# Unrolling the first feed-forward stage and giving it the first attention's preparation

## What was changed

Functions `first_ffn` and `layer_norm` replace `ffn0("f1", first=True)`, with all eight groups written out in place of a loop. The layer norm's normalisation goes from VectorE to ScalarE (as `Identity` with scale and bias). The loads of `x` and the blanking of the slots move into this stage (the former first block is gone), `x` in five pieces. The stage also does the attention's layer norm: the statistics of a group right after its rows are added, the rest three iterations later. `wide_constants` holds the attention's weights and bias table; its steps run inside this stage, mostly on GpSimd, with parts on ScalarE and the DMA queue. The preparation stage is gone from `wide_attention`, whose main part is unchanged. `ffn0` stays for the second feed-forward stage.

```diff
@@ the layer norm, its parts
+            def newton(dve, h):
...
+                nc.vector.scalar_tensor_tensor(shift[:, T], mv[:, T, 0], -1.0, rstd[:, T], ALU.mult,
+                                               ALU.mult).then_inc(r_ok, 1)
+
+            def normalise(act, g):
+                act.wait_ge(r_ok, 5 * (piece(g) + 1))
+                if g >= slots_of_rows:
+                    act.wait_ge(tp_ok, g + 1 - slots_of_rows)
+                for j in range(4):
+                    t = 4 * g + j
+                    n = nc.scalar.activation(rows(g, j), x[:, t, :], ACT.Identity, bias=shift[:, t:t + 1],
+                                             scale=rstd[:, t:t + 1])
+                n.then_inc(xn_ok, 1)
@@ the first feed-forward stage
+            CUTS1, CUTS2 = (0, 4, 8, 16, 24, 32), (0, 8, 16, 24, 32)
+            LOADS = (0, 4, 8, 16, 24, 32)
...
+                    @block.gpsimd
+                    def _(pool):
...
+                        before.power(pool, 0)
+                        before.power(pool, 1)
+                        before.power(pool, 2)
+                        prep.rows_left(pool)
+                        before.power(pool, 3)
+                        nc.gpsimd.memset(blank[:], 0.0).then_inc(made, 1)
...
+                        prep.rows_table(pool)
+                        before.power(pool, 4)
...
+                        prep.scale_query(pool)
+                        after.power(pool, 0)
+                        prep.low(pool, 0)
+                        added(0)
+                        added(1)
+                        after.power(pool, 1)
+                        prep.low(pool, 1)
+                        prep.low(pool, 2)
+                        added(2)
+                        added(3)
+                        after.power(pool, 2)
+                        prep.mask(pool)
+                        added(4)
+                        added(5)
+                        after.power(pool, 3)
+                        added(6)
+                        added(7)
...
+                    @block.tensor
...
+                        for g in range(GROUPS):
+                            up(g)
+                            if g > 0:
+                                down(g - 1)
+                            if g + 2 < GROUPS:
+                                before.turn(pe, g + 2)
+                            if g >= 3:
+                                after.turn(pe, g - 3)
+                        down(GROUPS - 1)
+                        for g in range(GROUPS - 3, GROUPS):
+                            after.turn(pe, g)
...
+                    @block.scalar
...
+                        for g in range(GROUPS + 4):
+                            if g >= 4:
+                                after.high(act, g - 4)
+                            if 3 <= g < GROUPS + 3:
+                                after.normalise(act, g - 3)
+                            if g + 3 < GROUPS:
+                                before.normalise(act, g + 3)
+                            if g < GROUPS:
+                                silu(g)
+                            if g == 1:
+                                prep.left(act)
+                            if 2 <= g < 5:
+                                prep.high(act, g - 2)
+                            if g + 2 < GROUPS:
+                                before.high(act, g + 2)
...
+                    @block.vector
...
+                        def add(g):
+                            dve.wait_ge(down_ok, g + 1)
+                            rows = x[:, g * 4:g * 4 + 4, :]
+                            nc.vector.scalar_tensor_tensor(rows, po[:].rearrange("p (j c) -> p j c", j=4), 0.5, rows,
+                                                           ALU.mult, ALU.add).then_inc(x_ok, 1)
+                            dve.wait_ge(x_ok, g + 1)
+                            after.stats(dve, 4 * g, 4 * g + 4)
+                            if g % 2 == 1:
+                                after.start(dve, g // 2)
...
+                        for g in range(GROUPS + 4):
+                            if g >= 4:
+                                after.low(dve, g - 4)
+                            if g in (3, 5, 7, 9):
+                                after.newton(dve, (g - 3) // 2)
+                            if g in (1, 3):
+                                before.newton(dve, (g - 1) // 2 + 3)
+                            if g < GROUPS:
+                                gated(g)
+                            if g in (0, 2):
+                                read(g // 2 + 3)
+                            if g + 2 < GROUPS:
+                                before.low(dve, g + 2)
+                            if 1 <= g <= GROUPS:
+                                add(g - 1)
@@ the attention's constants, run inside the stage above
+                def rows_left(pool):
+                    pool.wait_ge(r_in, 32)
+                    nc.gpsimd.tensor_copy(rows[:], tab[:, :, 0:1].broadcast_to([P, H, BAND])).then_inc(rows_ok, 1)
...
+                def scale_query(pool):
+                    pool.wait_ge(q_in, 16)
+                    nc.gpsimd.tensor_scalar(w_sb[:, 0, :], w_sb[:, 0, :], scale, None, ALU.mult).then_inc(q_ok, 1)
...
+                def high(act, i):
+                    act.wait_ge((q_ok, k_in, v_in)[i], (1, 16, 16)[i])
+                    nc.scalar.activation(Wh[:, i, :], w_sb[:, i, :], ACT.Copy).then_inc(hi_ok, 1)
...
+                def low(pool, i):
+                    pool.wait_ge(hi_ok, i + 1)
+                    nc.gpsimd.tensor_tensor(Wl[:, i, :], w_sb[:, i, :], Wh[:, i, :].bitcast(F), ALU.subtract).then_inc(lo_ok, 1)
@@ the program
-        ffn0("f1", first=True)
-        wide_attention("a0", D0, 1.0 / 8.0, wq, wk, wv, wp, bp, table)
+        with ExitStack() as ctx:
+            consts = wide_constants(ctx, "a0", D0, 1.0 / 8.0, wq, wk, wv, wp, bp, table)
+            first_ffn("f1", consts)
+            wide_attention("a0", D0, consts)
         ffn0("f2")
```

More of the change, by code:

```diff
@@ L88, in program @@
         blank = sbuf(top, "blank", [P, ST, ROW])
[L89 to L112, removed]
+        (blanked,) = sems(top, "top", "blanked")
         def norm_parts(ctx, tag, keep=None, pieces=2, loads=None):
@@ L203, in norm_parts, with layer_norm, piece, stats @@
             return parts
-        def ffn0(tag, first=False):
-            with ExitStack() as ctx:
-                ln = norm_parts(ctx, f"{tag}n", pieces=4, loads=loaded if first else None)
+        def layer_norm(ctx, tag, cuts, bank, rows, slots_of_rows):
+            st = sbuf(ctx, f"{tag}st", [P, TILES, 6])
+            mv = sbuf(ctx, f"{tag}mv", [P, TILES, 2])
+            ve, rs, t1, rstd, shift = (sbuf(ctx, f"{tag}{n}", [P, TILES]) for n in ("ve", "rs", "t1", "rstd", "shift"))
+            stat_ok, ve_ok, rs_ok, r_ok, xn_ok, tp_ok, hi_ok, lo_ok = sems(
+                ctx, tag, "stat_ok", "ve_ok", "rs_ok", "r_ok", "xn_ok", "tp_ok", "hi_ok", "lo_ok")
+            def piece(g):
+                return next(h for h in range(len(cuts) - 1) if cuts[h + 1] > 4 * g)
+            def stats(dve, first, end):
+                for t in range(first, end):
+                    nc.vector.bn_stats(st[:, t, :], x[:, t, :]).then_inc(stat_ok, 1)
+            def start(dve, h):
+                a, b = cuts[h], cuts[h + 1]
+                dve.wait_ge(stat_ok, a + b)
+                for t in range(a, b):
+                    nc.vector.bn_aggr(mv[:, t, :], st[:, t, :]).then_inc(stat_ok, 1)
+                dve.wait_ge(stat_ok, 2 * b)
+                nc.vector.tensor_scalar(ve[:, a:b], mv[:, a:b, 1], EPS, None, ALU.add).then_inc(ve_ok, 1)
+            def power(pool, h):
+                T = slice(cuts[h], cuts[h + 1])
+                pool.wait_ge(ve_ok, h + 1)
+                nc.gpsimd.tensor_tensor(rs[:, T], ve[:, T], half[:, T], ALU.pow).then_inc(rs_ok, 1)
+            def newton(dve, h):
+                T = slice(cuts[h], cuts[h + 1])
+                dve.wait_ge(rs_ok, h + 1)
+                nc.vector.tensor_tensor(t1[:, T], rs[:, T], rs[:, T], ALU.mult).then_inc(r_ok, 1)
+                dve.wait_ge(r_ok, 5 * h + 1)
+                nc.vector.tensor_tensor(t1[:, T], t1[:, T], ve[:, T], ALU.mult).then_inc(r_ok, 1)
+                dve.wait_ge(r_ok, 5 * h + 2)
+                nc.vector.tensor_scalar(t1[:, T], t1[:, T], -0.5, 1.5, ALU.mult, ALU.add).then_inc(r_ok, 1)
+                dve.wait_ge(r_ok, 5 * h + 3)
+                nc.vector.tensor_tensor(rstd[:, T], rs[:, T], t1[:, T], ALU.mult).then_inc(r_ok, 1)
+                dve.wait_ge(r_ok, 5 * h + 4)
+                nc.vector.scalar_tensor_tensor(shift[:, T], mv[:, T, 0], -1.0, rstd[:, T], ALU.mult,
[9 more added lines that the diff above has]
+                n.then_inc(xn_ok, 1)
+            def turn(pe, g):
+                pe.wait_ge(xn_ok, g + 1)
+                before = [h for h in range(g) if bank(h) is bank(g)]
+                if before:
```

(99 more changed lines are left out.)

127 lines of the change are left out of this document (added).

## The computation

```python
x = L0_attn_x                                   # 8 x 512 tokens of 128 values
x = x + 0.5 * _L0_ffn_ref(_layernorm(x), w_gate, w_up, w_down)
x = x + _L0_attn_ref(_layernorm(x), Wq, Wk, Wv, Wp, bp, rel_table)
x = x + 0.5 * _L0_ffn_ref(_layernorm(x), w_gate, w_up, w_down)
x = x + 0.5 * _L1_ffn_ref(_layernorm(x), ...)   # mixture of 8 experts, top 2
x = x + _L1_attn_ref(_layernorm(x), ...)
x = x + 0.5 * _L1_ffn_ref(_layernorm(x), ...)

def _L0_ffn_ref(x, w_gate, w_up, w_down):       # int32 weights times 1/127, 384 hidden values
    h = silu(x @ wg.T) * (x @ wu.T)
    return h @ wd.T

def _L0_attn_ref(x, Wq, Wk, Wv, Wp, bp, rel_table):  # 16 heads of 64
    idx = clip(pos[None, :] - pos[:, None] + 16, 0, 32)
    scores = q @ k.T / 8 + transpose(rel_table[idx], (2, 0, 1))   # causal mask, softmax
    return concat_heads(softmax(scores) @ v) @ Wp + bp
```

## Baseline

| what | value |
|---|---|
| time, median of 3 runs (lowest to highest) | 1926.73 us (1926.67 to 1928.15) |
| the profiled execution's own time | 1923.69 us |
| its span | 1922.0 us |
| PE busy | 1509.9 us, 79% |
| DVE busy | 1293.5 us, 67% |
| ACT busy | 1030.5 us, 54% |
| POOL busy | 659.0 us, 34% |

### Its profile

How to read it: one execution, slowest core, us unless ns; L and a number is a source line. 1 busy time by engine, 2 the same in 40 slices (tenths; PEclk the granted TensorE clock), 3 DMA queues, 4 the chain that set the end, 5 groups by cost and what they waited for, 6 DMA issues and landing times. The chain is left out here.

```text
span 1922.0 us, 32078 instructions
## 1 busy us (share of the span) xinstructions
PE 1509.9 (79%) x10754; PEld 1114.0 (58%) x10754; DVE 1293.5 (67%) x5272; ACT 1030.5 (54%) x2452; POOL 659.0 (34%) x779
## 2 busy tenths in 40 slices
PE   6649999999999999876416951799999999641595
PEld 5526676676767667565316940566666666431595
DVE  6567777777777777564733538688888888574352
ACT  2317767767676676521102410698988898510241
POOL 1035545455454555410563641000000000046465
PEclk9859999999999999988657985699999999955798
DMA  8220000000000000001012531000000000101252
GB/s 183 74 65 1 1 2 1 1 1 2 1 1 2 1 1 1 1 13 44 30 53 70 118 47 30 1 1 1 2 2 1 2 1 1 45 26 53 68 121 29
DMA packets 75632, 52.86 MB, mean 28 GB/s; under 512 B 6408, under 2 KB 69642, under 8 KB 75472
## 3 DMA queue, kind: packets, MB, share of 16 engines
q1 hardware_dynamic: 59856, 40.62, 7.6%
q0 software_dynamic: 15616, 10.23, 3.8%
HBM read 28.25 MB, written 26.26 MB: 28 GB/s over the span
## 5 line engine op out<-in xcount | busy, mean ns | idle before, releaser
L539 POOL TENSOR_TENSOR a0prob<-a0prob,a0inv 128x512 f32<-128x512 f32 (+3 forms) x512 | 349.9, 720 | 331.4 <-DVE a0inv L743 331.4
L687 ACT ACTIVATE a0prob<-a0prob,a0nm 128x512 f32<-128x512 f32 (+3 forms) x512 | 281.7, 553 | 34.8 <-DVE a0nm L736 34.7
L1138 ACT ACTIVATE a1prob<-a1prob,a1nm 128x256 f32<-128x256 f32 (+3 forms) x512 | 248.9, 553 | 5.6 <-DVE a1nm L1224 5.6
L1224 DVE CUSTOM_DVE_ANT_0 a1prob<-a1ps,a1bias 128x512 f32<-128x512 f32 (+3 forms) x512 | 229.8, 486 | 24.3 <-issue 24.2
L736 DVE CUSTOM_DVE_ANT_0 a0prob<-a0ps,a0bias 128x512 f32<-128x512 f32 (+3 forms) x512 | 231.2, 482 | 1.4 <-issue 1.0
L994 PE MATMUL a1pt<-ident,a1prob 128*128 128x128 f32 x1280 | 188.3, 282 | 27.8 <-DVE a1PT L1233 19.3
L581 PE MATMUL a0pt<-ident,a0prob 128*128 128x128 f32 x1280 | 180.6, 280 | 5.8 <-POOL a0prob L539 5.1
L994 PEld LDWEIGHTS a1pt<-ident,a1prob 128*128 128x128 f32 x1280 | 142.9, 142 | 72.5 <-DVE a1PT L1233 26.7
L581 PEld LDWEIGHTS a0pt<-ident,a0prob 128*128 128x128 f32 x1280 | 140.6, 141 | 49.3 <-POOL a0prob L539 18.5
L1361 POOL MEMSET m2wg<- 128x128 f32 x1 | 0.2, 204 | 475.3 <-POOLq L72 475.3
L589 PE MATMUL a0pm<-a0PT,a0V 128*64 128x512 f32 (+3 forms) x1024 | 157.9, 445 | 0.0
(11 more groups left out here) (371 smaller groups left out, 3479.5 us busy)
## 6 DMA issues: line engine op xcount, KB each, us to landing
m1w<-in_W SPq DMA_DIRECT2D x24, 256.0 KB, 3.7
m2w<-in_W SPq DMA_DIRECT2D x24, 256.0 KB, 3.7
slots<-blank SPq DMA_DIRECT2D x16, 330.0 KB, 8.0
m1in<-slots SPq DMA_DIRECT2D x8, 330.0 KB, 3.6
m2in<-slots SPq DMA_DIRECT2D x8, 330.0 KB, 3.5
skew<-a0rows SPq DMA_DIRECT2D x1, 2056.0 KB, 9.8
x<-in_x SPq DMA_DIRECT2D x4, 512.0 KB, 6.1
a0bias<-skew SPq DMA_DIRECT2D x1, 2048.0 KB, 8.4
```

What stands on the lines that cost most here:

```text
L539: c = nc.gpsimd.tensor_tensor(s, s, inv[n % 2][a][:, i:i + 1].broadcast_to([P, (i + 1) * P]), ALU.mult)
L687: nc.scalar.activation(s, s, ACT.Exp, bias=negmax[n % 2][a][:, i:i + 1], scale=-1.0, accum_out=total[n % 2][a][:, i:i + 1]).then_inc(exp_o ...
L1138: nc.scalar.activation(s, s, ACT.Exp, bias=negmax[n % 2][a][:, i:i + 1], scale=-1.0).then_inc(exp_ok, 1)
L1224: nc.vector.tensor_tensor_reduce(out=prob[n % 2][a][:, START[i]:START[i] + w], in0=bank[:, at:at + w], in1=bias[:, n % G4 * G4 + a, S - w: ...
```

## On the chip

Run time went up by 1.5%.

The changed kernel takes 1955.05 us (median of 4 runs, 1953.83 to 1955.69) against 1926.7 us before: the ratio is 1.015, with a 95% interval of 1.0132 to 1.0167. It is slower by 28 us, where 27 us less was forecast. The profiled execution took 1955.69 us with a span of 1953.9 us, 31.9 us above the span of before; of these, 3 us are there because the profiled execution of the kernel before, at 1923.69 us, was that much under its median.

What follows compares the result with a forecast made beforehand. TensorE was taken to bound the first feed-forward stage, VectorE the preparation behind it. Removing the preparation saves 35 us, less 3 for transposes and 5 for stalls: 27 us less, 1900 us, range 1888 to 1911 us.

Steps and rivals of the forecast that it cites:

- What the stage's removal gives: Between the last feed-forward add and the attention's first matmul: 47.3 us shrink to a 12 us tail, 35 us less.
- The attention would begin at the low clock, in a tail that leaves TensorE idle: At the attention's start: low clock as before, TensorE idle in the tail; a high clock would save some 5 us more.
- At most a microsecond or two earlier: At the start of the feed-forward stage: the first matmul comes at most a microsecond or two earlier.
- 3 us for the attention's transposes on TensorE: Inside the feed-forward stage: TensorE also gets the attention's 32 transposes, estimated to give back 3 us.
- 5 us for stalls inside the stage: Inside the feed-forward stage: GpSimd's new work delays its powers and slows small VectorE operations, giving back 5 us.
- powers of the layer norm that wait in GpSimd's queue behind its new work: In GpSimd's queue: new work ahead of the powers delays Newton steps and ScalarE's normalising; part of the 5 us.
- VectorE's small operations slowed beside it: On VectorE beside GpSimd's work: a small operation takes 1.24 us instead of 0.16 us; part of the 5 us.
- The prediction's way to a slower kernel: All nine Newton steps meet GpSimd's work, VectorE loses some 45 us, kernel near 1933 us; chance of slower 0.04.

## Afterwards

### Why the prediction was wrong

The prediction was that the kernel would take 1900 us, 27 us less; it takes 1955.05 us, 28 us more. The times within the stage below are those of the profiled executions.

- **What the stage's removal gives: right in kind and nearly in size.** The forecast was that of the 47.3 us between the last add of the feed-forward stage and the attention's first matmul some 12 would stay. 14.65 us stayed, so 32.6 us were gained where 35 were forecast.
- **The attention would begin at the low clock, in a tail that leaves TensorE idle: right.** The granted clock is 0.50 (1.2 GHz) from 150 to 160 us, where TensorE was busy 3.57 us; the attention's first matmul started at 158.10 us.
- **"At most a microsecond or two earlier" at the start: wrong, 2.5 us later.** The first gate matmul went from 15.96 to 18.42 us, since VectorE takes the feed-forward weights before its first Newton step and the second group's normalising ends only at 17.6 us, its transposes standing ahead of that matmul in TensorE's queue.
- **3 us for the attention's transposes on TensorE: about right.** 24 of the 32 fall within the stage, at 0.36 to 0.43 us for each four, some 2.4 us.
- **5 us for stalls inside the stage: this is the step that failed.** From the first gate matmul to the last add the stage went from 62.9 to 125.0 us, 62 us more, where 8 more were forecast with the transposes. TensorE's idle time in it grew from 3.6 to 49.6 us and its busy time from 59.4 to 75.5 us. Nearly all of the idle time is eight waits, 48.9 us in all, for the gate product (VectorE's product of silu and up) that frees its two pairs of PSUM banks; before the change these waits came to 1.3 us.

**The main cause** is the order of issue. In every second iteration, VectorE's gate product stands behind a Newton step, and ScalarE's silu behind a normalising, whose statistics were made only at the end of the iteration before. The waits of these four iterations come to 38.5 of the 48.9 us. In the longer of them the whole chain of add, statistics, GpSimd's power, Newton step, normalising and silu runs while TensorE stands with full banks; in group 5 it stood from 97.1 to 107.57 us, behind an add that began at 95.20 us. With only the order changed, silu and gate product first, and every operation on its old engine, the waits fell from 48.9 to 21.4 us and the time from 1955 to 1928.4 us (ratio to before 1.0006, 0.9997 to 1.0016): the whole slowdown is gone. At most 5.7 of these 27.5 us can come from VectorE's small operations, which in the new order met less of GpSimd's work. I had compared the engines' busy times, found slack on each, and took the slack for room. It was room only for work that is ready when its turn comes, and I didn't follow the order in which the queues take it, though the diff shows it: the Newton step of a pair is called in the iteration right after the pair's last add.

The second cause is what GpSimd got to do. The prediction had named two ways, powers of the layer norm that wait in GpSimd's queue behind its new work, and VectorE's small operations slowed beside it, and put both within the 5 us. The first did not happen: ahead of each of the nine powers GpSimd stood idle for 2.4 to 18.2 us until VectorE's statistics were there. The second did, and cost 11.5 us by the durations. A third was not named: ScalarE's high part of the query weights waited for GpSimd's scaling of them, and held up the high part of `XT` by 5.6 us in group 3, within the longest wait, 15.9 us. With the copies, the scale of the query weights and the subtractions put back on VectorE and ScalarE, and nothing else, the time is 1940.8 us, some 14.5 us less by the ratios; with GpSimd only made to wait for four of the Newton steps it is 1948.3 us, 7 us less. The prediction's way to a slower kernel, 1933 us by all nine Newton steps slowed, was this second one. It exists, but it is the smaller part, and the measured time lies beyond it: four of the nine Newton steps met a long operation of GpSimd, with five operations of 1.96 to 3.55 us instead of 0.17.

The clock adds to both and is a consequence. The mean granted clock in the stage was 1.00 before and 0.81 after; where TensorE had stood for 10.47 us, its next matmuls followed one another at 0.43 us instead of 0.23, and a group's down product took 3.90 us where one at the full clock took 2.84. Of the 16 us that TensorE was busy more, the transposes are some 2.4 us. The rest is what I take for the low clock, an estimate: behind each of the five longest waits (5.35 to 15.89 us) six matmuls followed at 0.43 us, 1.2 us more, and the down products behind four of them took 3.13 to 4.12 us, 3.9 us more together, which makes some 10 of the 13.6 us. The Trainium skill ("TensorE: Matmul & The Clock Gate", What's actually happening) says that the array's clock falls to half after idleness and returns with activity; the stretch from 150 to 160 us, at 0.50 with 3.57 us busy, agrees, and so do the matmuls behind the wait of 10.47 us, which came at 0.23 us again from 115.14 us.

With silu and gate product first, and the copies, the scale and the subtractions back on VectorE and ScalarE, the kernel takes 1921.4 us (ratio 0.9964), and with the normalising back on VectorE as well 1911.7 us (ratio 0.9917, 0.9901 to 0.9934), with 10.7 us of waits. So the idea of the change holds, worth 15 us when nothing that can't be ready stands in front of what TensorE waits for. Against the sum of the prediction, the first gate matmul of that kernel comes 2.3 us later than before, its stage takes 81.3 us where 62.9 + 8 = 70.9 us were forecast, and its tail 14.3 us instead of 12. What makes the stage 10 us longer than forecast stays open: VectorE and TensorE are equally busy in it (69 of 83 us), and no run takes these apart.

### What to carry to other kernels

Slack of an engine, as a share of busy time, is no promise that work fits in: go through each in-order queue and ask of every operation put ahead of another whether its input is ready by then. Put first what frees the banks of the engine that bounds the stage, and give anything with a chain over several engines a lag that covers the latest member of its batch, not the first. When work moves to an idle engine, look for what waits behind it there, and for what runs beside it.

### What the runs showed of the hardware that I had not expected

A small VectorE operation beside a long one of GpSimd doesn't become slower by a factor; it ends when the other ends. An operation of 128x8 elements with both inputs in SBUF, 0.17 us alone, took 2.29 us beside a subtraction of GpSimd that took 2.34, 3.55 us beside a copy of 3.61 us, and 1.96 us beside a mask of 2.01 us; one that started when the first of two subtractions was nearly through took only 0.49 us. The pair beside the copy, in the timeline of the changed kernel:

```profile
20.02 3.61 POOL L701 COPY a0rows<-a0rel 128x4112 f32<-128x4112 f32 x1
20.11 3.55 DVE L218 TENSOR_TENSOR f1nt<-f1nrs 128x8 f32<-128x8 f32 x1
```

The gate product, which reads one input from PSUM, took 1.28 us for two at 106.83 us in the changed kernel, overlapping GpSimd's row addition for 0.8 us, as it does alone. But VectorE's normalising, a `tensor_scalar` with one tensor input, in SBUF, did wait: where it was back on VectorE, four took 1.11 us alone and 2.08 us beside a row addition:

```profile
55.63 1.11 DVE L235 TENSOR_SCALAR f1yn<-x,f1mrstd,f1mshift 128x128 f32<-128x128 f32 x4
56.65 2.08 DVE L235 TENSOR_SCALAR f1xn<-x,f1nrstd,f1nshift 128x128 f32<-128x128 f32 x4
...
56.82 1.32 POOL L332 TENSOR_TENSOR x<-x,a0row 128x512 f32<-128x512 f32 x1 [4.29 <-DVE f1yn L235]
```

The Trainium skill ("SBUF — State Buffer", Who interferes with whom) says that a VectorE instruction with two SBUF inputs contends with a GpSimd instruction that reads SBUF, and that the port pair they share is an exclusive lock; the trace agrees. The same section of the Trainium skill says that a VectorE instruction with at most one SBUF input does not contend, outside the 2-port modes, which `tensor_scalar` can enter; the gate product agrees with the rule, and the normalising would fall under the exception, though no run here shows its mode.

A normalising of 128x128 took ScalarE 0.41 us (1.64 us for four) and VectorE, when nothing of GpSimd's met it, 0.27 us (1.10 us for four), so moving eight of them in each iteration to the idle engine made the work longer by half.
